# A two-image attention and WKV block: the Gram matrices taken by heads on 32 columns each, image 1's statistics on ScalarE, one q/k tap added by DMA, and a new order of calls

**Trace summary.** One profiled execution on the slowest core, in us unless ns is written; L12 is line 12 of the kernel. 1 busy time (PEld: TensorE's weight loads), 2 busy tenths in 40 slices (PEclk: granted clock), 3 DMA queues, 4 the chain that ended last, 5 costly groups with the idle time before them and its releaser, 6 DMA issues. The chain is left out here.

```text
span 369.9 us, 5159 instructions; the slowest of 8 cores (367.7 to 369.9 us)
## 1 busy us (share of the span) xinstructions
PE 346.1 (94%) x1738; PEld 212.8 (58%) x1738; DVE 328.9 (89%) x458; ACT 237.8 (64%) x396; POOL 35.6 (10%) x81
## 2 busy tenths in 40 slices
PE   7999999999999999999999996999999868869994
PEld 6858989986977676488877871433233221212331
DVE  3649999998998899999999999888899699799983
ACT  1062655525966289697795758476997876755773
POOL 9120100150100001000000000010000000000040
PEclk9999999999999999999999999699999998998999
DMA  7994032065220621429501100036200002312066
GB/s 174 250 242 125 2 93 72 0 127 129 42 46 0 114 57 16 73 62 284 76 0 44 36 23 1 0 42 154 34 6 15 0 4 43 54 38 28 10 69 101
DMA packets 8770, 24.84 MB, mean 67 GB/s; under 512 B 2212, under 2 KB 2436, under 8 KB 8168
## 3 DMA queue, kind: packets, MB, share of 16 engines
q1 hardware_dynamic: 6720, 18.59, 19.9%
q0 software_dynamic: 2016, 5.90, 11.9%
q10 hardware_dynamic: 8, 0.02, 0.0%
HBM read 13.43 MB, written 5.90 MB: 52 GB/s over the span
## 5 line engine op out<-in xcount | busy, mean ns | idle before, releaser
L585 PE MATMUL bank<-w_qk,conv_a 128*128 128x192 f32 x288 | 56.1, 330 | 0.0
L585 PE MATMUL bank<-w_qk,conv_b 128*128 128x192 f32 x288 | 54.6, 326 | 0.0
L585 PEld LDWEIGHTS bank<-w_qk,conv_a 128*128 128x128 f32 x288 | 47.3, 189 | 9.3 <-issue 9.2
L585 PEld LDWEIGHTS bank<-w_qk,conv_b 128*128 128x128 f32 x288 | 48.1, 190 | 0.0
L1088 ACT ACTIVATE qk_sb<-bank 128x384 f32<-128x384 f32 x32 | 15.4, 485 | 34.2 <-PE bank L585 17.5
L1572 DVE TENSOR_TENSOR_SCAN den<-keep_space,den,gain_space 128x512 f32<-128x512 f32 x24 | 30.7, 1280 | 3.6 <-ACT gain_space L1167 2.7
L1546 DVE TENSOR_TENSOR_SCAN top<-derived,top,bank 128x512 f32<-128x512 f32 x24 | 30.7, 1279 | 3.4 <-PE bank L719 1.4
L1441 DVE SCALAR_TENSOR_TENSOR v_conv<-mix_space,vec,v_conv 96x2048 f32<-96x2048 f32 x14 | 32.7, 2339 | 0.1
L1441 DVE SCALAR_TENSOR_TENSOR v_conv<-kv_space,vec,v_conv 96x2048 f32<-96x2048 f32 x14 | 32.7, 2341 | 0.0
L1596 DVE TENSOR_TENSOR_SCAN num<-keep_space,num,gain_space 128x512 f32<-128x512 f32 x24 | 30.8, 1281 | 2.2 <-PE bank L734 1.5
L598 PEld LDWEIGHTS bank<-qk_sb 128*96 128x96 f32 x256 | 24.3, 164 | 6.3 <-ACT qk_sb L1088 3.3
(11 more groups left out here) (201 smaller groups left out, 650.5 us busy)
## 6 DMA issues: line engine op xcount, KB each, us to landing
xy<-x_dram SPq DMA_DIRECT2D x8, 384.0 KB, 9.4
out_dram<-v_conv POOLq DMA_DIRECT2D x14, 192.0 KB, 3.8
conv_c<-x_dram SPq DMA_DIRECT2D x12, 128.0 KB, 4.7
v_conv<-ring_space POOLq DMA_DIRECT2D x2, 768.0 KB, 9.0
out_dram<-xy SPq DMA_DIRECT2D x1, 1536.0 KB, 8.3
conv_a<-x_dram SPq DMA_DIRECT2D x8, 144.0 KB, 3.1
conv_b<-x_dram SPq DMA_DIRECT2D x8, 144.0 KB, 4.9
out_dram<-xy SPq DMA_DIRECT2D x1, 1152.0 KB, 6.7
```

The lines of the kernel that those rows point to most:

```text
L585: ins = mm(acc, rows, weight, start=(b == 0), stop=(b == 6))
```

**Timings so far.**

| what | before |
|---|---|
| median time of 3 | 371.75 us (371.7 to 372.67) |
| profiled execution, its own time | 371.76 us |
| span of its slowest core | 369.9 us (cores: 367.7 to 369.9) |
| mean granted TensorE clock of the cores | 0.975 to 0.988 |
| TensorE busy | 346.1 us (94%), weight loads 212.8 us |
| VectorE busy | 328.9 us (89%) |
| ScalarE busy | 237.8 us (64%) |
| GpSimd busy | 35.6 us (10%) |
| ScalarE's copies into `qk_sb` | 32 of 128x384, 485 ns each, 15.4 us |
| `gram` matmuls | 256 passes of 128x96, 26.1 us |

**Computes.**

```python
def _L0(x, w_qkv, w_dw, w_proj, temperature):      # heads = 4, hd = 24
    qkv = einsum('bchw,oc->bohw', x, w_qkv[:, :, 0, 0])
    qkv = depthwise_3x3(qkv, w_dw)                 # SAME
    q, k, v = split(qkv, 3, axis=1)                # each b, heads, hd, h*w
    q, k = _l2norm(q), _l2norm(k)                  # along the 4096 tokens
    attn = softmax(einsum('bhcn,bhdn->bhcd', q, k) * temperature, axis=-1)
    out = einsum('bhcd,bhdn->bhcn', attn, v).reshape(b, c, h, w)
    return einsum('bchw,oc->bohw', out, w_proj[:, :, 0, 0])

def _L1(x, Wk, Wv, Wr, Wo, ln_g, ln_b, w_decay, u):
    k, v, r = tokens(x) @ Wk.T, tokens(x) @ Wv.T, tokens(x) @ Wr.T
    x_bi = 0.5 * (wkv_scan(k, v) + flipped(wkv_scan)(k, v))
    return layernorm(sigmoid(r) * x_bi) * ln_g + ln_b, times Wo

x = x + _L0(_gn(x), ...)
x = x + _L1(_gn(x), ...)
```

**Modification.** Before, `gram` does four matmuls of 96 by 96 for each pair of blocks (8 passes). Now it does eight: for each block and head, 24 q columns and a column of ones are the weights, on 32 columns of the array, and 72 columns (squared k, k, q) move. The column of ones sums the squares of k. ScalarE makes the squares in a second instruction after each copy. What follows works on 128 x 24 (a head on each 32 partitions) in place of 96 x 192, with no mask. Image 1's statistics are four sums and four sums of squares on ScalarE. One of eight VectorE taps of each of the three q/k parts is made by ScalarE into a buffer of its own and added by a DMA of GpSimd. The first loads, the first matmuls (more and shorter ones without use, `tap_weights` with 128 rows, of which 124 are zero, the statistics' matmuls with 56 columns in place of 1) and the order of the calls of all engines are different.

```diff
+GRAM = 3 * HD
+QK_TAPS = TAPS - 1
-WARM = 24
+WARM = 36
+FILL = 56
-        qk_sb = [sb(f"qk_sb{s}", [128, 2, 2 * C]) for s in range(2)]
+        qk_sb = [sb(f"qk_sb{s}", [128, 2, HEADS, GRAM + 1]) for s in range(2)]
...
             load_x(0, *range(X_PARTS))
-            for dst, src in ((w_all[:, :, :], w96[:, 0:10, :]), (vec[:, :], vecs)):
-                sp.dma_start(dst, src).then_inc(S["weights"], 16)
             sp.dma_start(w_rows, wrows).then_inc(S["w_rows"], 16)
             sp.dma_start(w_qk1, wqk).then_inc(S["qk1_weights"], 16)
+            sp.dma_start(taps_ident[:, :], taps_eye).then_inc(S["taps_ident"], 16)
+            for dst, src in ((w_all[:, :, :], w96[:, 0:7, :]), (vec[:, :], vecs)):
+                sp.dma_start(dst, src).then_inc(S["weights"], 16)
             load_block(0, 0)
-            sp.dma_start(taps_ident[:, :], taps_eye).then_inc(S["taps_ident"], 16)
...
+            def add_qk_taps(*parts):
+                for part in parts:
+                    pool.wait_ge(S["qk_taps"], (part + 1) * QK_TAPS)
+                    pool.wait_ge(S["qk_side"], part + 1)
...
+                    pool.dma_start(acc, qk_side[part], accum_op=ALU.add).then_inc(S["qk_sum"], 16)
...
             def gram(n, *pairs):
...
-                    for h in range(2):
-                        for p in range(2):
-                            part = qk_sb[pr % 2][:, h, p * C:(p + 1) * C]
-                            ins = mm(gram_bank[0:C, (2 * n + p) * C:(2 * n + p + 1) * C], part, part,
-                                     start=(pr == 0 and h == 0 and p == 0),
-                                     stop=(pr == PAIRS - 1 and h == 1), skip_group_check=True)
+                    for t in range(2):
+                        for h in range(HEADS):
+                            part = qk_sb[pr % 2][:, t, h, :]
+                            ins = mm(gram_bank[32 * h:32 * h + HD + 1, n * GRAM:(n + 1) * GRAM], part[:, 2 * HD:], part[:, 0:GRAM],
+                                     start=(pr == 0 and t == 0), stop=(pr == PAIRS - 1 and t == 1), skip_group_check=True)
...
-            def cosines(n):
+            def key_norms(n):
...
-                for p in range(2):
-                    ins = mm(small[0:C, (1 + p) * C:(2 + p) * C], probs[n][:, p, :], ident, start=True, stop=True)
+                for h in range(HEADS):
+                    ins = mm(small[32 * h:32 * h + 32, C:C + HD], ones_rows[h], key_sums[n][:, :], start=True, stop=True)
...
-            warm(*range(12))
-            tap_weights(*range(4))
-            warm(*range(12, 18))
+            warm(*range(34))
+            tap_weights(0, 1, 2)
             group_deviation(0)
...
+            def channel_sums(*parts):
+                for g in parts:
...
+                    run(v_conv[1][:, g * T // X_PARTS:(g + 1) * T // X_PARTS], xy[1][:, g * T // X_PARTS:(g + 1) * T // X_PARTS], ACT.Copy,
+                        accum_out=x_sums[:, g:g + 1]).then_inc(S["x_sum"], 1)
+            def channel_squares(*parts):
...
+                    run(v_conv[1][:, g * T // X_PARTS:(g + 1) * T // X_PARTS], xy[1][:, g * T // X_PARTS:(g + 1) * T // X_PARTS], ACT.Square,
+                        bias=moments[1][:, 0:1], scale=-1.0, accum_out=x_squares[:, g:g + 1]).then_inc(S["x_square"], 1)
...
+            def qk_side_tap(*parts):
...
+                    run(qk_side[part].rearrange("p (r w) -> p r w", w=HW), src, ACT.Copy, scale=dw_qk[:, column:column + 1]).then_inc(S["qk_side"], 1)
...
             def copy_qk(n, *pairs):
...
-                    run(qk_sb[pr % 2][:, :, :], qk_bank[pr % 2][:, 0:4 * C].rearrange("p (h o) -> p h o", h=2),
-                        ACT.Copy).then_inc(S["qk_sb"], 1)
+                    both = qk_bank[pr % 2][:, 0:4 * C].rearrange("p (t h o) -> p t h o", t=2, h=HEADS)
+                    run(qk_sb[pr % 2][:, :, :, HD:GRAM], both, ACT.Copy).then_inc(S["qk_sb"], 1)
+                    run(qk_sb[pr % 2][:, :, :, 0:HD], both[:, :, :, 0:HD], ACT.Square).then_inc(S["qk_sb"], 1)
...
             def constants():
...
+                v.memset(taps, 0.0).then_inc(S["blank"], 1)
...
             def squared_norms(n):
...
-                for p in range(2):
-                    STT(probs[n][:, p, :], gram_bank[0:C, (2 * n + p) * C:(2 * n + p + 1) * C], 1.0, ident, ALU.mult, ALU.mult,
-                        accum_out=norms[n][:, p:p + 1]).then_inc(S["sumsq"], 1)
+                TS(key_sums[n][:, :], gram_part(n, 0), -WIDEST, WIDEST, ALU.max, ALU.min).then_inc(S["key_sum"], 1)
+                STT(probs[n][:, :], gram_part(n, 2), 1.0, own[:, :], ALU.mult, ALU.mult,
+                    accum_out=norms[n][:, HD + 1:HD + 2]).then_inc(S["sumsq"], 1)
```

More of the change, by code:

```diff
@@ L174, in build @@
         ring = [ring_space[0:C, s * TC:(s + 1) * TC] for s in range(RING)]
+        qk_side = [tile[:, 0:BOUT] for tile in (top, den, num)]
         qk_a, qk_b = ring_space[:, 0:2 * BOUT], gain_space[:, 0:BOUT]
@@ L214, in build @@
         }
-        ONCE = ("apart", "blank", "warmed", "qk1_weights", "w_qk1", "taps_ident", "qk_first_tap", "qk_taps", "tap_rows", "select", "weights", "taps", "w_rows", "wqk", "cleared", "padded", "decay", "neg_decay", "eps", "out_gain", "out_w", "out_w_sb", "part_last", "summed", "final")
+        ONCE = ("bias_qk", "bias_qk_sb", "qk_side", "qk_sum", "x_sum", "x_total", "mean_x", "x_square", "x_squares", "own", "ones", "apart", "blank", "warmed", "qk1_weights", "w_qk1", "taps_ident", "qk_first_tap", "qk_taps", "tap_rows", "select", "weights", "taps", "w_rows", "wqk", "cleared", "padded", "decay", "neg_decay", "eps", "out_gain", "out_w", "out_w_sb", "part_last", "summed", "final")
         S = {name: sem("s_" + name) for name in (*PARTS, *ONCE)}
@@ L377, in clear_tiles @@
                 ins.then_inc(S["cleared"], 1)
-                nc.gpsimd.memset(attn[:, :, :], 0.0)
+                nc.gpsimd.memset(attn[:, :], 0.0)
+                for tile in qk_sb:
+                    nc.gpsimd.memset(tile[:, :, :, GRAM:GRAM + 1], 1.0).then_inc(S["ones"], 1)
                 for tile in (pad_a, pad_b):
@@ L468, in out_weights @@
                 pe.wait_ge(S["out_gain"], 1)
-                pe.wait_ge(S["bias_v_sb"], count(0, "bias_v_sb", 2))
-                mm(small[0:C, 0:C], center, w_gain, start=True, stop=True)
+                pe.wait_ge(S["bias_v_sb"], count(0, "bias_v_sb", 1))
+                mm(small[0:C, 0:C], center, w_gain[:, :], start=True, stop=True)
                 mm(small[0:C, C:C + 1], w_oT, ln_b, start=True, stop=True).then_inc(S["out_w"], 1)
@@ L485, in group_deviation @@
                     pe.wait_ge(S["out_w_sb"], 2)
-                mm(small[0:C, GN[n] + 15:GN[n] + 16], apart, moments[n][:, 0:1], start=True, stop=True).then_inc(S["deviation"], 1)
+                if n:
+                    mm(deviation_at[n], apart, moments[n][:, 0:1], start=True, stop=True).then_inc(S["deviation"], 1)
+                else:
+                    mm(small[0:C, 0:FILL], apart, moments[n][:, 0:1].broadcast_to([C, FILL]), start=True, stop=True).then_inc(S["deviation"], 1)
             def group_mean(n):
@@ L501, in group_variance @@
                 for l in range(4):
-                    ins = mm(small[:, GN[n] + 4 + l:GN[n] + 5 + l], select[:, l, :], spread[n][:, 1:2], start=True, stop=True)
+                    if n:
+                        ins = mm(variance_at[n][:, l:l + 1], select[:, l, :], spread[n][:, 1:2], start=True, stop=True)
+                    else:
+                        ins = mm(small[:, (l + 1) * FILL:(l + 2) * FILL], select[:, l, :], spread[n][:, 1:2].broadcast_to([C, FILL]), start=True, stop=True)
                 ins.then_inc(S["gvar"], 1)
@@ L508, in value_bias, with qk_bias @@
                 shift = gshift[n][0:C, 3:4]
[L509 to L515, removed]
+                mm(small[0:C, GN[n] + 8:GN[n] + 9], w_vT, shift, start=True, stop=True).then_inc(S["bias_v"], 1)
+            def qk_bias():
+                pe.wait_ge(S["gshift"], 1)
+                pe.wait_ge(S["qk1_weights"], 16)
+                shift = gshift[0][0:C, 3:4]
+                mm(small[:, QKB:QKB + 1], w_qk1[:, 0:128], shift, start=True, stop=True)
+                for half in (slice(0, 64), slice(64, 128)):
+                    ins = mm(small[half, QKB + 1:QKB + 2], w_qk1[:, 128:], shift, start=True, stop=True)
+                ins.then_inc(S["bias_qk"], 1)
             def qk_1x1(*units):
@@ new lines, in _ @@
+            value_1x1(1, 3, 4)
+            gram(0, 10, 11)
+            turn(0, *range(26, 30))
+            gram(0, 12, 13)
+            turn(0, 30, 31)
+            value_1x1(1, 5)
+            gram(0, 14, 15)
+            value_1x1(1, 6, 7)
+            key_norms(0)
+            conv(1, 0, 1, 2)
+            projection_weights(0)
+            conv(1, 3)
+            value_mean(0)
+            project(0, 0, 1)
+            group_mean2(0)
+            project(0, *range(2, 8))
+            group_variance2(0, 0)
@@ L838, in _ @@
             group_variance2(0, 3, 4)
```

(247 more changed lines are left out.)

701 lines of the change are left out of this document (318 added, 383 removed).

**After the run.** The kernel now needs 3.8% less time.

The kernel after took 358.54 us (median of 4 runs, 358.17 to 360.3) against 372.21 us before: a ratio of 0.962, 95% interval 0.958 to 0.967, or 13.7 us.

What follows compares the result with a forecast made beforehand. TensorE and VectorE were taken to bound the kernel together from about 30 to 230 us. From 371.75 us, 2 at the start and 5 in the middle, less a little lost in ScalarE waits, gave about 365 us, range 358 to 371.5.

Steps and rivals of the forecast that it cites:

- Two engines are full from 30 to 230 us, and a gain needs both relieved: Middle stretch: TensorE busy all 20 us and VectorE 19.8 from 40 to 60 us, so relieving only one gains nothing.
- VectorE loses about 9 us: Image 1's eight statistics (5.4 us) and three taps (3.8 us) leave VectorE; small instructions gained and saved about even.
- A Gram pass takes an estimated 0.035 us, so TensorE saves 5 us: TensorE's Gram work: 256 passes at 0.09 us, 23 us, become 512 at 0.035 us, 18 us, four heads side by side.
- the smaller saving: In the middle stretch, only the smaller of TensorE's and VectorE's savings counts toward the time: 5 us.
- 2 us at the start: VectorE's 2.34 us wait for a matmul before the first norm shrinks, with that matmul and weights earlier: 2 us gained.
- After 230 us the work is the same: The stretch behind 230 us was claimed to have unchanged work; the sum has no gain there.
- ScalarE takes 23 us more and has room for it: ScalarE adds 32 squares, eight passes over 1024 tokens and three taps, about 23 us, against 132 us free.
- The way to the other side, a narrow pass as dear as a wide one: Narrow Gram passes at 0.09 us cost TensorE 23 us more, about half hidden: about 381 us; chance of slower 0.08.

**Why the prediction had the side right and half the size.**

**The main cause.** The kernel is 13.7 us faster because VectorE reaches image 0's first scan of keys 12.0 us earlier (114.0 instead of 126.0 us), with 9.2 us less work and 2.8 us less idle time up to there; from that scan to the end both kernels take nearly the same, 243.9 and 242.4 us. It takes three things at once, and the sizes below overlap, so they don't add up to 13.7:

- Lighter VectorE work. With the statistics and the taps put back on VectorE in the new kernel it took 369.0 us, 10.5 more. Up to some 2 us of that are a stop of TensorE that the edit brought with it.
- Lighter TensorE work. With the Gram passes run twice in the new kernel, which puts back 8.1 of the 13.3 us saved, it took 362.8 us, 4.3 more.
- The new start and order of the calls. With all the lighter work in the old start and order the kernel took 373.4 us, and with some calls of ScalarE moved 372.3 us, against 372.2 before: nothing gained on the slowest core, 3.0 us at best on the median core. VectorE had 8 us less to do and stood 8 to 12 us longer, for first taps of ScalarE, for the Gram sums and, for 4 of the 12 us, for a lower clock of TensorE. With the new start, and the new order only up to image 0's mix at about 95 us, it took 364.4 us.

Of the 9.2 us less work up to the scan 8.0 are the lighter work; a value tap of 2.3 us only moved behind the scan, and a `memset` of 1.3 us is new. Two things no run tests. One is the new start without the new order: by the traces VectorE has normalized its tiles and made three q/k taps by 28.0 us, and with the lighter work in the old start and order by 30.3 us, so some 2.3 us lie there. The other is the new start and order with all the old work. As undoing the two reliefs one by one costs 10.5 and 4.3 us, 14.8 together and more than the whole gain, they are probably worth nothing by themselves; that is an estimate.

Gram by heads alone in the old kernel took 372.3 us, the time before.

**The steps of the prediction.**

The forecast was 365 us and a gain of 7; measured were 358.54 us and a gain of 13.7. That the time still lies in the stated range, 0.5 us above its lower end, is luck: the sum had one term far off and left another out.

- *Two engines are full from 30 to 230 us, and a gain needs both relieved.* Right as far as the first scan: relief of TensorE alone gave 0.998, undoing VectorE's relief took back three quarters of the gain, and running the Gram passes twice took back a third. Behind that scan the median cores of all the kernels lie within 3 us of each other, apart from the one kernel whose clock stayed at 0.81.
- *VectorE loses about 9 us.* It lost 8.0 us up to the scan, measured with the old order.
- *A Gram pass takes an estimated 0.035 us, so TensorE saves 5 us.* This is the step that failed. No row gave the 0.035. The pass took 0.020 us (32 in 0.64 us), and the Gram matmuls' busy time fell from 26.1 to 12.8 us, by 13.3. The matmuls of four heads do run side by side, as was read from the 32-column key matmuls. The Trainium skill ("TensorE: Matmul & The Clock Gate", section "Wait — 56ns, not 53.3ns?") puts the least step from the start of one matmul to the next at about 25 ns. Here the 32 passes came every 20 ns, two passes for each float32 matmul; counted by the pass that is less, and the measurement decides. With 13 us saved on TensorE the smaller saving would have been VectorE's 8, and the sum 371.75 - 2 - 8 = about 362.
- *2 us at the start.* The size is about right, the place is not. The wait of 2.34 us for the first statistics' matmul fell to 0.85 us, but the copy behind it came only 0.6 us earlier, since the statistics themselves were done 0.9 us later. By 28.0 us VectorE had normalized its tiles and made three q/k taps; before it had done the same, and 0.6 us of image 1's statistics, by 30.4 us. That is 1.8 us for the same work.
- *After 230 us the work is the same.* True as far as seen: the time from the first scan on fell by only 1.5 us.
- *What the sum left out: the order of the calls.* It took the two savings as if they would come out whole in any order. They do not: in the old order they came out as nothing on the slowest core. And the new order puts one value tap of 2.3 us behind the first scan. That, less the new `memset`, and somewhat shorter waits are the likely way from 362 to 358.5; it is worked out from the trace and no run isolates it.
- *ScalarE takes 23 us more and has room for it.* It took 17.3 us more, and on the average it had the room (busy 237.8 to 255.1 us, 72% of the span). In the old order its added work was just what VectorE waited for at 45 us, 5.8 us long.
- *The way to the other side, a narrow pass as dear as a wide one.* It did not happen.

**What to carry to other kernels.**

With two engines full side by side and each in a written order, price a relief by the mark where both meet (here the Gram sums and the first scan) and not by sums of busy time: count busy and idle time of the engine that sets the mark up to it, before and after. Lighter work in an old order can turn almost wholly into waits; change the order with it, or expect little. When an experiment undoes a part, look first whether it made an engine stand that stood nowhere before, and at the granted clock behind the stop: here the two kernels with the same work differ by 16.6 us, more than the part. And where the metric is the slowest core, look at the others too: a stretch of lower clock on one core of eight hid a gain of 3 us on the rest.

**What the runs showed of the hardware.**

- A long stretch of lower clock can follow a short stop of TensorE. In the kernel with the statistics back on VectorE it stood 4.15 us at 45.6 us; behind the stop the granted clock was 0.50 (the 1.2 GHz level), for a few us near 1.00, and from about 60 to 220 us 0.81, on all eight cores of the profiled execution, and the kernel took 385.6 us. In its three other executions two cores of eight kept a mean clock of 0.98 and took 361.0 to 363.7 us with the same calls, so the order that makes the stop does not always bring the low clock. With that stop taken away the kernel took 369.0 us, though a stop of 6.4 us came at 67 us in that run: there the clock went to 0.50 and was back at 1.00 from 80 us on. Why the clock stayed low for 160 us behind the one stop and for some 10 behind the other isn't known. The Trainium skill ("TensorE: Matmul & The Clock Gate", Part 1) tells of a third state of 13/16, 0.81, once three cores of a die run dense matmuls. The 0.81 agrees; but the other kernels here ran as dense on eight cores and were at 1.00 for most of their profiled executions (before, the mean clock was 0.975 to 0.988 with TensorE busy for 94%).
- The clock can fall while TensorE counts as busy: from 57.65 to 60.7 us of the kernel with Gram by heads alone it ran narrow Gram passes and one-column matmuls and was busy but for 0.36 us, and the clock then was 0.50 from 62 to 64 us. Before, with the same one-column matmuls between wide Gram passes and no wait, it stayed at 1.00. Whether the narrow passes or the short wait made the difference isn't shown.
- Four matmuls of 25 weight columns and 72 moving columns on four column groups start every 0.020 us, passes counted singly (32 in 0.64 us), so a Gram matrix split by heads costs half of the full one (12.8 against 26.1 us) though it has twice the passes.
